# A decoder layer on eight cores: the job order of each engine and the order of the loads written anew

**Profile.** How to read it: one execution, slowest core, us unless ns; L and a number is a source line. 1 busy time by engine, 2 the same in 40 slices (tenths; PEclk the granted TensorE clock), 3 DMA queues, 4 the chain that set the end, 5 groups by cost and what they waited for, 6 DMA issues and landing times.

```text
span 111.5 us, 1644 instructions; the slowest of 8 cores (108.9 to 111.6 us)
## 1 busy us (share of the span) xinstructions
PE 92.0 (83%) x563; PEld 63.5 (57%) x563; DVE 85.4 (77%) x142; ACT 53.8 (48%) x110; POOL 51.1 (46%) x43
## 2 busy tenths in 40 slices
PE   6619979994799577999999999989799889279950
PEld 6517764561265312177598998878676439228820
DVE  0000738999997989998999999999999998918421
ACT  2202777969436225498666959751611240063110
POOL 1000000029108592006979989999997049600011
PEclk9999999999998887588888888888888888866885
DMA  1969999999999985000000000000000000000000
GB/s 35 224 212 334 297 263 298 338 273 309 342 331 328 342 278 231 10 0 0 6 0 0 0 0 0 0 6 0 0 0 0 0 6 0 3 0 0 0 0 24
DMA packets 4039, 12.51 MB, mean 112 GB/s; under 512 B 704, under 2 KB 1344, under 8 KB 3776
## 3 DMA queue, kind: packets, MB, share of 16 engines
q1 hardware_dynamic: 3600, 12.09, 34.5%
q10 hardware_dynamic: 432, 0.33, 1.4%
HBM read 12.35 MB, written 0.07 MB: 111 GB/s over the span
## 4 chain that ended last, share of the span: by engine, by line
DVE 51%; PE 21%; issue 9%; POOL 7%; DMA 7%; ACT 3%; POOLq 1%; DVEq 0%
DMA probs<-in_w_q 7%; DVE mx_q L653 6%; DVE mx_blocks L636 6%; DVE ffn L646 6%; PE ps L729 6%; DVE w_t L661 4%; DVE mx_q L657 3%; DVE k_sin L621 3%; PE ps L713 3%; PE ps L799 3%; PE ps L722 3%; POOL mx_s L341 3%; POOL small L301 3%; DVE mx_blocks L639 2%; DVE work L568 2%
## 5 line engine op out<-in xcount | busy, mean ns | idle before, releaser
L334 POOL TENSOR_TENSOR ffn<-ffn,mx_blocks 128x1024 f32<-128x1024 f32 x6 | 13.3, 2231 | 23.9 <-DVE mx_blocks L641 23.9
L341 POOL TENSOR_TENSOR mx_s<-mx_q,mx_blocks 128x1024 bf16<-128x1024 bf16 x6 | 15.3, 2553 | 5.0 <-DVE mx_q L657 5.0
L866 PE MATMUL ps<-values,probs 128*128 128x129 f32 x96 | 15.8, 313 | 1.3 <-POOL probs L317 0.9
L866 PEld LDWEIGHTS ps<-values,probs 128*128 128x128 f32 x96 | 14.9, 222 | 3.0 <-POOL probs L317 1.4
L440 ACT ACTIVATE probs<-ps,small 128x256 f32<-128x256 f32 x24 | 12.6, 562 | 4.1 <-PE ps L848 4.1
L301 POOL TENSOR_SCALAR small<-small 128x1 f32<-128x1 f32 x4 | 2.8, 704 | 18.6 <-DVE small L489 18.6
L646 DVE SCALAR_TENSOR_TENSOR ffn<-mx_c,ffn 128x1024 f32<-128x1024 bf16 x6 | 10.7, 1792 | 0.0
L722 PE MATMUL ps<-warm 128*128 128x128 bf16 x118 | 9.6, 259 | 1.0 <-DVE warm L476 1.0
L848 PE MATMUL ps<-q_t,k_ctx_t 128*128 128x256 f32 x32 | 10.3, 441 | 0.0
L722 PEld LDWEIGHTS ps<-warm 128*128 128x128 bf16 x118 | 8.9, 119 | 1.7 <-DVE warm L476 1.0
L653 DVE SCALAR_TENSOR_TENSOR mx_q<-mx_c,ffn 128x1024 bf16<-128x1024 bf16 x6 | 9.7, 1612 | 0.0
(11 more groups left out here) (157 smaller groups left out, 187.4 us busy)
## 6 DMA issues: line engine op xcount, KB each, us to landing
ffn<-in_ffn SPq DMA_DIRECT2D x6, 512.0 KB, 15.1
wq<-in_wq SPq DMA_DIRECT2D x1, 2048.0 KB, 21.4
wo<-in_wo SPq DMA_DIRECT2D x1, 2048.0 KB, 27.1
ctx_t<-in_ctx_t SPq DMA_DIRECT2D x1, 512.0 KB, 8.6
wk_ctx<-in_wk_ctx SPq DMA_DIRECT2D x1, 512.0 KB, 9.7
wv_ctx<-in_wv_ctx SPq DMA_DIRECT2D x1, 512.0 KB, 10.9
wk<-in_wk SPq DMA_DIRECT2D x1, 512.0 KB, 13.2
wv<-in_wv SPq DMA_DIRECT2D x1, 512.0 KB, 16.1
```

The source lines that it names most:

```text
L334: pool.tensor_tensor(by_block(ffn[:, i]), by_block(ffn[:, i]), per_block(mx_blocks[:, 1, i]), ALU.mult)\
L341: pool.tensor_tensor(by_block(mx_s[:, i % 2]), by_block(mx_q[:, i % 2]), per_block(mx_blocks[:, 2, i]), ALU.mult)\
L866: last = pe.matmul(ps[:, o_bank(g, r), r * VW:(r + 1) * VW], probs[:, i, r * P:(r + 1) * P], values[:, kt, g], start=(i % KT == 0 and r == ...
```

**Timings so far.**

| what | value |
|---|---|
| median of 3 runs | 113.08 us (112.28 to 113.14) |
| span of the profiled execution on the page's core | 111.5 us (111.6 us on the slowest) |
| spans of the eight cores | 108.9 to 111.6 us |
| busy, TensorE | 92.0 us (83%) |
| busy, VectorE | 85.4 us (77%) |
| busy, ScalarE | 53.8 us (48%) |
| busy, GpSimd | 51.1 us (46%) |
| loads | 12.51 MB, nearly all in the first 44 us |
| chain that ended last | VectorE 51%, TensorE 21%, no visible wait 9%, GpSimd 7%, DMA 7%, ScalarE 3% |

**Task.**

```python
x = layernorm(x + attn(x))        # x (2, 256, 256) f32, eps 1e-5, no weights
x = layernorm(x + xattn(x, ctx))  # ctx (2, 512, 256)
x = layernorm(x + ffn(x))

attn:  q, kv = x @ W_q.T, x @ W_kv.T          # 16 heads of 16
       qf, kvf = unit(fft(q)), unit(fft(kv))  # complex, unit length of each head's vector
       out = ifft(qf * cumsum(kvf, axis=1)).real @ W_o.T
xattn: q = rope(rms_norm(x @ wq) * q_norm_w)  # 16 heads of 128
       k, v = x @ wk, x @ wv                  # 4 kv heads of 128; k: rms_norm, weight, rope
       k_ctx, v_ctx = ctx @ wk_ctx, ctx @ wv_ctx   # k_ctx: rms_norm, weight; no rope, no mask
       p = softmax(q k_full.T / sqrt(128) + causal mask on the 256 own positions)
       out = (p @ v_full) @ wo
ffn:   q_act, q_w: blocks of 32 along the last axis share a power of two,
       each element rounded to a tiny float (limits 7.5 and 6.0)
       gate, up = q_act(x) @ q_w(w_gate).T, q_act(x) @ q_w(w_up).T      # 1024 wide
       out = q_act(silu(gate) * up) @ q_w(w_down).T
```

**Modification.** The five lists are replaced. The jobs, their code and their counts stay as they were, but for one more wait, that of `fold` for its load. Among the differences: ScalarE copies the features ahead of the first two splits into halves ("high"); `mx_scale` 0 comes behind both products and the tables of the rotation ahead of them; `down_turn` 0 comes behind `xq`; `warm` 2 comes ahead of `down_turn` 1 and `residual`; `mx_round` 5 and `mx_clip` 5 come behind `quant_x`; `mx_back` 4 has its clip two jobs earlier; the wq, ffn3, rope_q and w_ot loads move ahead, and wv_ctx, wk and mask back. The diff leaves out the middle of TensorE's and ScalarE's lists, the attention units, which are interleaved anew as well.

```diff
--- before.py
+++ after.py
@@ -55,57 +55,57 @@
 
 
 PE_ORDER = [
-    ("warm", 0), ("features", 0), ("features", 1), ("project", 0), ("project", 1), ("k_ctx", 0), ("combine_out", 0),
-    ("k_ctx", 1), ("k_ctx", 2), ("cumsum", 0), ("k_ctx", 3), ("v_ctx", 0), ("spec_turn", 0), ("k_sums", 0), ("v_ctx", 1),
-    ("attn_out", 0), ("spec_turn", 1), ("v_ctx", 2), ("attn_out", 1), ("v_ctx", 3), ("x1_turn", 0), ("k_select", 0),
-    ("q_project", 0), ("x1_turn", 1), ("q_project", 1), ("v_seq", 0), ("k_seq", 0), ("k_seq", 1), ("q_turn", 0),
-    ("v_seq", 1), ("k_sums", 1), ("scores", 0), ("scores", 1), ("scores", 2), ("k_select", 1), ("products", 0),
-    ("products", 1), ("products", 2), ("scores", 3), ("scores", 4), ("scores", 5), ("scores", 6), ("products", 3),
...
-    ("fold", 0), ("heads", 4), ("warm", 1), ("down_turn", 0), ("xq", 0), ("gate", 0), ("down_turn", 1), ("residual", 0),
-    ("warm", 2), ("iq", 0), ("iq", 1), ("iq", 2), ("down", 0), ("iq", 3), ("down", 1), ("down", 2), ("down", 3),
+    ("warm", 0), ("features", 0), ("features", 1), ("project", 0), ("project", 1), ("combine_out", 0), ("k_ctx", 0),
+    ("k_ctx", 1), ("k_ctx", 2), ("cumsum", 0), ("k_ctx", 3), ("v_ctx", 0), ("spec_turn", 0), ("spec_turn", 1),
+    ("v_ctx", 1), ("attn_out", 0), ("v_ctx", 2), ("k_sums", 0), ("attn_out", 1), ("v_ctx", 3), ("x1_turn", 0),
+    ("q_project", 0), ("q_project", 1), ("k_select", 0), ("x1_turn", 1), ("q_turn", 0), ("k_seq", 0), ("k_seq", 1),
+    ("v_seq", 0), ("v_seq", 1), ("k_sums", 1), ("scores", 0), ("scores", 1), ("k_select", 1), ("products", 0),
+    ("products", 1), ("scores", 2), ("scores", 3), ("scores", 4), ("scores", 5), ("q_turn", 1), ("scores", 6),
...
+    ("o_turn", 2), ("products", 23), ("products_b", 18), ("heads", 0), ("products_b", 19), ("o_turn", 3), ("heads", 1),
+    ("products_b", 20), ("heads", 2), ("products_b", 21), ("products_b", 22), ("products_b", 23), ("heads", 3),
+    ("o_turn", 4), ("fold", 0), ("heads", 4), ("warm", 1), ("xq", 0), ("down_turn", 0), ("gate", 0), ("warm", 2),
+    ("down_turn", 1), ("residual", 0), ("iq", 0), ("iq", 1), ("iq", 2), ("iq", 3), ("down", 0), ("down", 1), ("down", 2),
+    ("down", 3),
 ]
 ACT_ORDER = [
-    ("high", 0), ("high", 1), ("features", 0), ("features", 1), ("high", 2), ("spec", 0), ("spec", 1), ("root", 0),
-    ("root", 1), ("m_out", 0), ("k_ctx", 0), ("k_ctx", 1), ("k_ctx", 2), ("high", 3), ("k_ctx", 3), ("v_ctx", 0),
-    ("mx_abs", 0), ("spec_turn", 0), ("mx_abs", 1), ("spec_turn", 1), ("k_sums", 0), ("high", 4), ("v_ctx", 1),
-    ("v_ctx", 2), ("x1_turn", 0), ("k_root", 0), ("q_sq", 0), ("q_root", 0), ("v_ctx", 3), ("x1_turn", 1), ("q_sq", 1),
-    ("q_root", 1), ("exp_table", 0), ("v_seq", 0), ("k_seq", 0), ("k_seq", 1), ("q_turn", 0), ("v_seq", 1), ("k_sums", 1),
-    ("exp", 0), ("exp", 1), ("exp", 2), ("mx_abs", 2), ("exp", 3), ("exp", 4), ("exp", 5), ("exp", 6), ("exp", 7),
...
-    ("o_turn", 0), ("mx_abs", 5), ("exp", 22), ("exp", 23), ("o_turn", 1), ("o_turn", 2), ("o_turn", 3), ("o_turn", 4),
-    ("silu_table", 0), ("xq", 1), ("down_turn", 0), ("silu", 0), ("down_turn", 1), ("iq", 0), ("iq", 1), ("iq", 2),
-    ("iq", 3),
+    ("features", 0), ("features", 1), ("high", 0), ("high", 1), ("spec", 0), ("spec", 1), ("root", 0), ("root", 1),
+    ("m_out", 0), ("k_ctx", 0), ("high", 2), ("v_ctx", 0), ("spec_turn", 0), ("spec_turn", 1), ("k_ctx", 1), ("v_ctx", 1),
+    ("k_ctx", 2), ("k_ctx", 3), ("mx_abs", 0), ("k_sums", 0), ("mx_abs", 1), ("x1_turn", 0), ("v_ctx", 2), ("q_sq", 0),
+    ("q_root", 0), ("high", 3), ("x1_turn", 1), ("high", 4), ("q_sq", 1), ("k_root", 0), ("q_root", 1), ("k_seq", 0),
+    ("v_ctx", 3), ("exp_table", 0), ("k_seq", 1), ("v_seq", 0), ("q_turn", 0), ("v_seq", 1), ("k_sums", 1), ("exp", 0),
...
+    ("exp", 22), ("o_turn", 1), ("exp", 23), ("silu_table", 0), ("o_turn", 2), ("o_turn", 3), ("mx_abs", 5),
+    ("o_turn", 4), ("xq", 1), ("silu", 0), ("down_turn", 0), ("down_turn", 1), ("iq", 0), ("iq", 1), ("iq", 2), ("iq", 3),
 ]
 DVE_ORDER = [
-    ("low", 0), ("low", 1), ("low", 2), ("norm_sum", 0), ("norm_sum", 1), ("unit", 0), ("unit", 1), ("mx_scale", 0),
-    ("product", 0), ("product", 1), ("mx_scale", 1), ("norm", 0), ("mx_add", 0), ("scale", 0), ("norm", 1), ("low", 3),
-    ("x1_low", 0), ("scale", 1), ("low", 4), ("tables", 0), ("x1_low", 1), ("q_rope", 0), ("k_inv", 0), ("q_scale", 0),
-    ("mx_round", 0), ("q_rope", 1), ("k_turn", 0), ("q_scale", 1), ("k_sel", 1), ("k_turn", 1), ("mx_clip", 0),
-    ("mx_add", 1), ("mx_scale", 2), ("mx_round", 1), ("mx_add", 2), ("mx_clip", 1), ("mx_round", 2), ("mx_turn", 0),
-    ("drain", 0), ("mx_add", 3), ("drain", 1), ("mx_clip", 2), ("mx_round", 3), ("mx_turn", 1), ("mx_clip", 3),
-    ("mx_add", 4), ("drain", 2), ("mx_add", 5), ("drain", 3), ("mx_round", 4), ("mx_turn", 2), ("drain", 4),
-    ("mx_turn", 3), ("halves", 0), ("mx_clip", 4), ("mx_round", 5), ("mid_norm", 0), ("mx_clip", 5), ("centre", 0),
-    ("quant_x", 0), ("gate", 0), ("fin", 0),
+    ("low", 0), ("low", 1), ("norm_sum", 0), ("norm_sum", 1), ("unit", 0), ("unit", 1), ("tables", 0), ("low", 2),
+    ("product", 0), ("product", 1), ("mx_scale", 0), ("norm", 0), ("mx_scale", 1), ("scale", 0), ("norm", 1),
+    ("x1_low", 0), ("mx_add", 0), ("q_rope", 0), ("scale", 1), ("q_scale", 0), ("x1_low", 1), ("low", 3), ("mx_round", 0),
+    ("low", 4), ("mx_clip", 0), ("mx_add", 1), ("k_inv", 0), ("k_turn", 0), ("mx_round", 1), ("q_rope", 1), ("k_turn", 1),
+    ("mx_clip", 1), ("k_sel", 1), ("q_scale", 1), ("mx_scale", 2), ("mx_add", 2), ("drain", 0), ("mx_turn", 0),
+    ("drain", 1), ("mx_turn", 1), ("mx_add", 3), ("mx_round", 2), ("mx_round", 3), ("mx_clip", 2), ("mx_add", 4),
+    ("drain", 2), ("drain", 3), ("mx_turn", 2), ("mx_clip", 3), ("mx_round", 4), ("halves", 0), ("drain", 4),
+    ("mx_clip", 4), ("mx_add", 5), ("mx_turn", 3), ("mid_norm", 0), ("centre", 0), ("quant_x", 0), ("mx_round", 5),
+    ("mx_clip", 5), ("gate", 0), ("fin", 0),
 ]
 POOL_ORDER = [
-    ("mx_unit", 0), ("mx_unit", 1), ("norm", 0), ("mx_unit", 2), ("norm", 1), ("mx_unit", 3), ("k_seq", 0), ("k_seq", 1),
-    ("k_add", 0), ("k_inv", 0), ("k_add", 1), ("mask", 4), ("mask", 5), ("mx_back", 0), ("mx_unit", 4), ("mask", 10),
-    ("mask", 11), ("mx_back", 1), ("mx_unit", 5), ("mask", 16), ("mask", 17), ("mask", 18), ("mask", 19), ("mx_back", 2),
-    ("mx_back", 3), ("mx_back", 4), ("norm", 2), ("mx_back", 5), ("norm", 3),
+    ("mx_unit", 0), ("mx_unit", 1), ("norm", 0), ("mx_unit", 2), ("norm", 1), ("mx_unit", 3), ("k_seq", 0), ("k_add", 0),
+    ("k_inv", 0), ("k_seq", 1), ("mask", 4), ("mask", 5), ("k_add", 1), ("mask", 10), ("mask", 11), ("mx_unit", 4),
+    ("mx_back", 0), ("mask", 16), ("mask", 17), ("mx_back", 1), ("mask", 18), ("mask", 19), ("mx_back", 2),
+    ("mx_unit", 5), ("mx_back", 3), ("mx_back", 4), ("norm", 2), ("mx_back", 5), ("norm", 3),
 ]
 
 LOADS = [
-    "ctx_t", "wk_ctx", "idft", "wv_ctx", "w_ot", "x_tok", "cum", "ffn0", "fold", "ffn1", "mask", "wk", "ident", "ffn2",
-    "rope_q", "ffn3", "wv", "wq", "rope_k", "wo", "ffn5", "ffn4",
+    "ctx_t", "wk_ctx", "w_ot", "idft", "ident", "rope_q", "cum", "wv_ctx", "ffn3", "x_tok", "ffn0", "ffn1", "ffn2", "wq",
+    "ffn5", "fold", "wk", "rope_k", "wv", "ffn4", "wo", "mask",
 ]
 
 
@@ -902,6 +902,7 @@
                 elif what == "fold":
 
                     pe.wait_ge(S["halves_done"], 1)
+                    pe.wait_ge(S["d_fold"], 16)
                     for side in range(2):
                         pe.matmul(side_rows(y_sum, side), fold, side_cols(y_halves, side), start=False, stop=False)
```

More of the change, by code:

```diff
@@ new lines @@
+    ("v_seq", 0), ("v_seq", 1), ("k_sums", 1), ("scores", 0), ("scores", 1), ("k_select", 1), ("products", 0),
+    ("products", 1), ("scores", 2), ("scores", 3), ("scores", 4), ("scores", 5), ("q_turn", 1), ("scores", 6),
+    ("products", 2), ("scores", 7), ("products", 3), ("scores", 8), ("products", 4), ("scores", 9), ("scores", 10),
+    ("scores", 11), ("scores", 12), ("scores", 13), ("products", 5), ("scores", 14), ("scores", 15), ("scores", 16),
+    ("products", 6), ("products", 7), ("scores", 17), ("products", 8), ("products", 9), ("scores", 18), ("products", 10),
@@ new lines @@
+    ("scores", 19), ("products", 11), ("scores", 20), ("scores", 21), ("products", 12), ("products", 13), ("scores", 22),
+    ("o_turn", 0), ("products", 14), ("products", 15), ("o_turn", 1), ("products", 16), ("products", 17),
+    ("products", 18), ("scores", 23), ("products", 19), ("products", 20), ("products", 21), ("products", 22),
+    ("o_turn", 2), ("products", 23), ("products_b", 18), ("heads", 0), ("products_b", 19), ("o_turn", 3), ("heads", 1),
+    ("products_b", 20), ("heads", 2), ("products_b", 21), ("products_b", 22), ("products_b", 23), ("heads", 3),
@@ L78 @@
-    ("mx_abs", 0), ("spec_turn", 0), ("mx_abs", 1), ("spec_turn", 1), ("k_sums", 0), ("high", 4), ("v_ctx", 1),
```

(20 more changed lines are left out.)

**Outcome.** Change in run time: -7.5%.

The kernel takes 104.56 us (median of 5 runs, 104.03 to 106.77) against 113.08 us; the ratio to before is 0.925, with a 95% interval of 0.919 to 0.931, so 8.5 us less. I had forecast 108.9 us, with a range of 105.5 to 112.0.

A forecast was written before the change was run, and what follows sets the result against it. VectorE, never resting from about 33 us to the residual's last norm, then one chain to the final norm, set the time; start 3 plus end 2.2 made 5.2, less about one: 113.1 less 4.2 is 108.9 us, range 105.5 to 112.0.

The forecast's parts named there:

- one microsecond off for new collisions: Across the kernel: VectorE-GpSimd collisions and waits in the drains' fixed order eat about one of the 5.2 us gained.
- The start: Start: earlier feature copies (about 2 us) and uncontended products (2.5 us), less costs, net 3 us for attention and what follows.
- The forecast cost: Start: first norm waits on GpSimd behind two block scalings (3.8 us); features ahead of VectorE's splits delay those 1 us.
- GpSimd's late start on the norm behind the attention: End: with last-chunk rounding and clipping moved, GpSimd is free for that norm, gaining 0.8 us.
- the stretched exponent operation: End: the small exponent operation no longer takes 1.80 us beside a scaling back; predicted size 1.6 us.
- the last chunk's clipping on VectorE: End: the clipping (1.17 us) leaves the path around the last norm for VectorE's wait on the gate.
- The rounding of the last chunk ahead of that norm: End: the rounding (1.2 us) leaves the path around the last norm for VectorE's wait on the gate.
- the listed terms: End: rounding 1.2, clipping 1.17, GpSimd free for the norm 0.8, uncontended exponent operation; together taken as about 3.3 us.
- The costs of the new tail: End: chunk 4's turn ahead of the gate gives back 0.7 us, the last scaling back beside the gated product 0.4.

The follow-up runs named there:

- the new tail alone: Kernel before with the new lists only from the norm behind the attention to the end: 108.81 us against 113.58, ratio 0.955.
- the new start with the new loads alone: Kernel before with the new lists up to the sums of the keys and the new load order: 110.56 us against 113.58, ratio 0.970.
- the new middle alone: Kernel before with the new lists only from the first attention units to the norm behind the attention: 113.35 us against 113.58, ratio 0.994.
- the old middle put back into the new kernel: New kernel with the old lists from the first attention units to the norm behind the attention: 106.26 us against 112.95, ratio 0.941.

**Why the forecast had the direction right and the size wrong.**

The forecast was 4.2 us less; 8.5 us less were measured. Two steps of the forecast failed and account for the difference; its smaller misses nearly cancel. It took one microsecond off for new collisions of VectorE and GpSimd and for waits in the order of the drains, where the new order of the attention gives 1.8 us once the rest is new; and it had no term for TensorE's clock, which gives 1.7 us.

The main cause of the measured outcome is that in the old order VectorE and GpSimd stood in each other's way: the same 142 VectorE instructions cost 85.2 us of busy time before and 71.1 us after (medians of the cores), and with most of GpSimd's block work left out of the old order the kernel fell from 113.6 to 97.1 us. The new order takes that stretch out of the products at the start and out of the chain around the norm behind the attention, and there it is time; the shorter chain also keeps TensorE's clock up behind it. By stage, the new tail alone took the kernel from 113.6 to 108.8 us, the new start with the new loads alone to 110.6 us, the new middle alone to 113.4 us; and the old middle put back into the new kernel cost 1.6%. How much of the gain of the start and of the middle is stretch, and how much the order itself, no run isolates.

- **The start was put at 3 us: right.** With the new start and loads alone the kernel gained 3.0%, about 3.4 us. Of the mechanism, both parts show: the feature copies go first, so that the products start 2.4 us earlier, and they no longer run beside a scaling (3.1 instead of 6.0 us for VectorE's operations of both, 0.27 instead of 1.98 us for one subtraction). The forecast cost also came: the first norm now stands behind two scalings on GpSimd, and of 5.1 us gained at the end of the products 3.4 are left behind the first scaling of x1 and 1.9 at the first score. That the whole is 3 us all the same is due to later stages, 0.9 us in the attention and some 0.3 us behind it, which the forecast did not name one by one.
- **GpSimd's late start on the norm behind the attention was put at 0.8 us and the stretched exponent operation at 1.6 us: right.** From that norm to the quantised x the median core took 6.0 us before and 3.4 us with the new tail alone, 2.6 us less; the exponent operation fell from 1.80 to 0.23 us. The other 1.0 us belongs to GpSimd's late start and to the last chunk's clipping on VectorE together, which lay beside each other, so that by the traces neither alone would have gained more than 0.3 us. The Trainium skill, SBUF — State Buffer, says in its section "SBUF: two separate sides" that the port pair that VectorE and GpSimd share is an exclusive lock: of two instructions that need it, the one that starts first holds it to its end, and the other blocks entirely. The trace agrees: a four-column operation that starts 0.14 us behind a GpSimd operation of 1.91 us takes 1.80 us, and 0.23 us without it.
- **The rounding of the last chunk ahead of that norm was counted at about 1 us (the listed terms add up to 4.8 us, of which the forecast took 3.3): with the attention's old order it is worth nothing.** With the new tail alone VectorE's idle time ahead of the norm grew from between 0 and 0.3 us to 1.16 us on six cores and 1.45 us on two, since the norm waits for TensorE's last head products. Before, VectorE was full up to the norm, but TensorE's chain from the last drain to that point (turn, copy, head products) needed the same 3.5 us. In the new order of the attention this changes: there VectorE arrives last. With the new middle alone and the rounding still ahead of the norm, the norm starts 4.2 us behind the last drain, and in the new kernel 2.5 us. So the term comes back as part of what the middle is worth in the whole.
- **The costs of the new tail were put at 0.7 us (the turn of chunk 4 ahead of the gate) and 0.4 us: wrong, they are 0.1 us each.** The turn was priced at its whole length, as if nothing ran beside it (0.70 us on core 0 before, at a clock of 0.81). At full clock it takes 0.61 us, and ScalarE's copy of the quantised x, which the gate waits for anyway, covers most. The first small operation on the gated product takes 0.27 instead of 0.17 us beside the last scaling back.
- **TensorE's clock was left out: a missing term of 1.7 us.** Before, TensorE idled 2.4 to 3.2 us ahead of the turn of the quantised x, and on every core the granted clock then fell to 0.50 (1.2 GHz) for at least 3 us; on most cores the eight gate matmuls took 1.92 us. In the new kernel it idles 1.3 us, the clock stays at 1.00 (2.4 GHz) on every core, and they take 1.05 us. Filling the gap in the old kernel with 32 more filler matmuls, with nothing else changed, gained 1.5%, about 1.7 us, and gave the gate 1.05 us. The Trainium skill, TensorE: Matmul & The Clock Gate, says under "What's actually happening" that the engine is throttled by default and that its activity releases it; the run with more filler matmuls agrees.
- **One microsecond was taken off for new collisions and waits in the drains: wrong in sign, and the largest miss, 2.8 us.** Collisions fell: 14 us less of VectorE's busy time, 9 of them with the new middle alone (76.4 us). That fall was worth only 0.6% alone; behind the new start and with the new tail it was worth 1.6%, 1.8 us. Alone, VectorE waited for GpSimd's scaling back instead (5.3 us on one core), and the last chunk's rounding, still ahead of the norm, made the norm late. Whether these two are all that the middle needs is not isolated. The traces show that VectorE fills the stage before (busy 38.9 of 39.4 us, and 38.5 us long even on a core whose clock was 0.81), and that after the change the stage follows TensorE's clock (34.8 us at 1.00, 37.8 us at 0.91), though VectorE still waits 5.6 us in it for the scaling back.

With the measured terms the sum is start 3.4, norm to quantised x 2.6, clock 1.7, middle 1.8, less 0.2 of costs, 9.3 us. That is 0.8 us above the 8.5 measured; the terms of the start, the clock and the middle come from ratios, each uncertain by 0.7 to 1.1 us.

**What to carry to other kernels.**

Where VectorE is full and yet an operation's duration varies between rows of one shape (1.2 and 2.4 us here), the busy time is not work: list which GpSimd operation lies beside each slow one, price the new order by the fast rows, and don't take off a flat sum for new collisions. Where a change shortens a wait of TensorE in a tail with little work, look at the granted clock behind that wait, since the matmuls behind it may take half the time (1.92 and 1.05 us here); a few more fillers are the cheapest test. A job moved off a full engine gains only if no other chain arrives at the same moment, which the idle column of the next job's row tells; and ask again once another stage has been reordered, as the rounding moved behind the norm was worth nothing with the attention's old order, and stood in the way with the new one.

**What the runs showed that was not expected.**

Taking the stretch away from VectorE need not gain: with the new middle alone its busy time fell by 8.8 us, and the kernel by 0.6%. And once VectorE is relieved, the attention stage follows TensorE's clock (34.8 us at 1.00, 37.8 at 0.91), where before it did not (39.4 us at 1.00, 38.5 at 0.81, the slower clock even with the shorter stage). With most of GpSimd's block work left out of the old order the same stage took 32.1 us, so GpSimd still has a share in the 34.8 us.
